# Rotary attention: the second-pass scores of two heads in two adjacent PSUM banks, with one exponential for both

**Profile.** One profiled execution on the slowest core, in us unless ns is written; L12 is line 12 of the kernel. 1 busy time (PEld: TensorE's weight loads), 2 busy tenths in 40 slices (PEclk: granted clock), 3 DMA queues, 4 the chain that ended last, 5 costly groups with the idle time before them and its releaser, 6 DMA issues. The chain is left out here.

```text
span 1879.1 us, 41474 instructions
## 1 busy us (share of the span) xinstructions
PE 1793.7 (95%) x13817; PEld 1002.2 (53%) x13817; DVE 1328.2 (71%) x4097; ACT 1154.0 (61%) x2671; POOL 614.0 (33%) x955
## 2 busy tenths in 40 slices
PE   6799999999988889999999999999999999999998
PEld 3323333333334456666666666666666666666643
DVE  6778888888827766666676676676676766666754
ACT  5438778778873356666666666566666666666522
POOL 6613223322332233333333333333333333333311
PEclk9769999999999999999999999999999999999999
DMA  4501111111101110010110100100100100100011
GB/s 123 155 1 45 32 38 45 39 31 45 28 27 45 51 43 24 27 41 23 34 33 23 38 30 23 38 30 23 38 29 23 40 27 23 45 23 23 30 40 40
DMA packets 61864, 71.17 MB, mean 38 GB/s; under 512 B 8098, under 2 KB 50882, under 8 KB 61734
## 3 DMA queue, kind: packets, MB, share of 16 engines
q1 hardware_dynamic: 61318, 68.49, 11.8%
q10 hardware_dynamic: 416, 1.25, 0.2%
HBM read 36.84 MB, written 11.56 MB: 26 GB/s over the span
## 5 line engine op out<-in xcount | busy, mean ns | idle before, releaser
L1461 POOL TENSOR_SCALAR room<-room,b_rden 128x768 f32<-128x768 f32 (+7 forms) x512 | 376.5, 748 | 745.6 <-DVE b_rden L1549 742.2
L1541 DVE CUSTOM_DVE_ANT_0 room<-ps,band 128x768 f32<-128x768 f32 (+7 forms) x512 | 386.9, 756 | 184.4 <-PE ps L1651 132.3
L1493 ACT ACTIVATE room<-room,b_neg_max 128x768 f32<-128x768 f32 (+7 forms) x512 | 398.6, 779 | 65.8 <-DVE b_neg_max L1545 60.9
L710 DVE TENSOR_REDUCE row_max<-ps 128x1 f32<-128x512 f32 (+4 forms) x768 | 369.6, 548 | 66.1 <-PE ps L771 64.3
L1504 ACT COPY probsT<-ps 128x512 f32<-128x512 f32 (+3 forms) x384 | 203.9, 531 | 277.8 <-PE ps L1662 277.6
L1662 PEld LDWEIGHTS ps<-identf,room 128*128 128x128 f32 x2304 | 262.4, 141 | 197.7 <-issue 118.8
L673 ACT ACTIVATE probs<-ps 128x512 f32<-128x512 f32 (+3 forms) x768 | 324.5, 507 | 63.2 <-PE ps L793 54.8
L1662 PE MATMUL ps<-identf,room 128*128 128x128 f32 x2304 | 351.1, 279 | 2.1 <-ACT probsT L1504 2.0
L1651 PE MATMUL ps<-pair_qk 64*128 64x512 f32 (+3 forms) x1536 | 318.9, 520 | 4.6 <-DVE b_max L1541 4.4
L771 PE MATMUL ps<-stack 64*128 64x128 bf16 (+3 forms) x1152 | 204.4, 287 | 8.2 <-DVE row_max L710 7.1
L1559 DVE COPY probsT<-ps 128x512 f32<-128x512 f32 (+3 forms) x384 | 188.2, 490 | 17.9 <-PE ps L1662 16.8
(11 more groups left out here) (175 smaller groups left out, 1725.0 us busy)
## 6 DMA issues: line engine op xcount, KB each, us to landing
batch_xT<-x_normT SPq DMA_DIRECT2D x33, 512.0 KB, 2.9
band<-bias_rows_dram SPq DMA_DIRECT2D x64, 128.0 KB, 2.1
stack<-qk_parts_dram SPq DMA_DIRECT2D x64, 96.0 KB
qk_parts_dram<-room SPq DMA_DIRECT2D x6, 768.0 KB, 4.9
stack<-qk_parts_dram SPq DMA_DIRECT2D x64, 64.0 KB
bias_rows_dram<-bias_rows_once_dram SPq DMA_DIRECT2D x16, 192.0 KB, 3.6
w_pair<-L_attn_b_Wq SPq DMA_DIRECT2D x33, 64.0 KB, 1.9
w_pair<-L_attn_b_Wk SPq DMA_DIRECT2D x33, 64.0 KB, 2.0
```

Source lines behind the costliest of these rows:

```text
L710: ins = dve.reduce_max(mx[:, kind, (h % 2) * 2 + h // 2, qt:qt + tiles], src, AX.X)
L1461: pool.tensor_scalar(p, p, rden[:, t % SLOTS, h:h + 1], 1.0, ALU.mult, ALU.mult).then_inc(norm_done, 1)
L1493: act.activation(p, p, ACT.Exp, bias=mneg[:, t % SLOTS, h:h + 1], scale=1.0 / HD_B, accum_out=den[:, t % SLOTS, h:h + 1]).then_inc(exp_don ...
L1541: dve.tensor_tensor_reduce(out=sc[:, slot, h, 0:w], in0=psS[h][:, 0:w], in1=band[par][:, h, T - w:T], scale=1.0, scalar=LOW, op0=ALU.add, ...
```

**Starting point.**

| | before |
|---|---|
| median of 3 runs | 1881.56 us (1877.53 to 1884.18) |
| profiled execution, its own time | 1880.88 us |
| its span | 1879.1 us |
| mean granted TensorE clock, share of full speed | 0.979 |
| busy over the span: PE, DVE, ACT, POOL | 95%, 71%, 61%, 33% |
| busy from 300 to 400 us (rotary attention): PE, DVE, ACT, POOL | 97.19, 85.26, 80.42, 30.45 us |
| granted clock from 300 to 400 us | 1.00 |

**Reference program.**

```python
def attn_a(x, Wqkv, Wo, bo):            # x: (4, 1024, 128)
    q, k, v = split_heads(x @ Wqkv)     # each (4, 16, 1024, 8)
    q = rope(q); k = rope(k)
    att = einsum('bhqd,bhkd->bhqk', q, k) * 8 ** -0.5
    att = softmax(where(causal, att, -inf))
    out = einsum('bhqk,bhkd->bhqd', att, v)
    return merge_heads(out) @ Wo + bo
x = x + attn_a(layernorm(x), ...)
x = x + ffn(layernorm(x), ...)
x = x + attn_b(layernorm(x), ...)
x = x + ffn(layernorm(x), ...)
```

**Modification.** A step's four heads become two pairs. The scores of a pair go into two adjacent banks, and one exponential of 2 x up to 512 elements reads both. The ring has two places of two banks instead of four of one; a transposed output or maximum now takes a whole place of two banks. The order in a step becomes: pair, place, place, pair, place, place, product. The accumulator of the weighted values moves from bank 6 to bank 2, the last transposed output to bank 7. The semaphores count pairs. The first pass, the zeroing and the product with the values are the same.

```diff
-RING_2 = 4
+RING_2 = 2
-IN_A_STEP = (0, "place", 1, "place", 2, "place", 3, "place", "product")
+IN_A_STEP = (0, "place", "place", 1, "place", "place", "product")
...
-            order += [("scores", u * (G4 * STEPS) + G4 * s + h) for h in range(G4)]
+            order += [("scores", (u * STEPS + s) * 2 + x) for x in range(2)]
...
-        psS = [bank(7), bank(0), bank(1), bank(2)]
+        psS = [bank(6, 2), bank(0, 2)]
         ps1 = [bank(RING + n) for n in range(RING)]
-        psO = bank(6)
+        psO = bank(2)
+        psLast = bank(7)
...
-                        wait_alone(pool, exp_done, u * (G4 * STEPS) + (G4 * s + 2 * x + 2), g.seen_pool)
+                        wait_alone(pool, exp_done, (u * STEPS + s) * 2 + (x + 1), g.seen_pool)
...
-                    for h in range(G4):
-                        act.wait_ge(s2_done, u * (G4 * STEPS) + (G4 * s + h + 1))
-                        if h == 0 and not (first and s < 3):
+                    for x in range(2):
+                        n = (u * STEPS + s) * 2 + x
+                        act.wait_ge(s2_done, n + 1)
+                        if x == 0 and not (first and s < 3):
                             act.wait_ge(pv_done, u * STEPS + (s - 2))
-                        act.activation(pt[s % 3][:, h, off:CH], ring("scores", u * (G4 * STEPS) + G4 * s + h)[:, off:CH], ACT.Exp,
-                                       scale=float(HD_A) ** -0.5).then_inc(exp_done, 1)
+                        act.activation(pt[s % 3][:, 2 * x:2 * x + 2, off:CH], ring("scores", n).rearrange("p (k q) -> p k q", k=2)[:, :, off:CH],
+                                       ACT.Exp, scale=float(HD_A) ** -0.5).then_inc(exp_done, 1)
...
-            def scores2(u, i, s, h):
+            def scores2(u, i, s, x):
                 qc, kt, off = SECOND_PASS[s]
-                n = u * (G4 * STEPS) + G4 * s + h
+                n = (u * STEPS + s) * 2 + x
                 ring_free("scores", n)
-                pe.matmul(ring("scores", n)[:, off:CH], k_side(i, h)[:, kt * P:(kt + 1) * P], q_side(i, h)[:, qc * CH + off:(qc + 1) * CH],
-                          start=True, stop=True).then_inc(s2_done, 1)
+                for k in range(2):
+                    h = 2 * x + k
+                    ins = pe.matmul(ring("scores", n)[:, k * CH + off:(k + 1) * CH], k_side(i, h)[:, kt * P:(kt + 1) * P],
+                                    q_side(i, h)[:, qc * CH + off:(qc + 1) * CH], start=True, stop=True)
+                ins.then_inc(s2_done, 1)
...
-                    pe.wait_ge(exp_done, u * (G4 * STEPS) + G4 * (s + 1))
+                    pe.wait_ge(exp_done, (u * STEPS + s) * 2 + 2)
```

More of the change, by code:

```diff
@@ L564, in half @@
                 if not (isinstance(u, int) and u + 3 >= UNITS):
-                    sp.wait_ge(s2_done, G4 * STEPS * (u + 1))
+                    sp.wait_ge(s2_done, 2 * STEPS * (u + 1))
                     load_stack(sp, g, u + 3, i)
@@ L649, in o_back @@
                     act.wait_ge(o_norm, n)
-                act.copy(o_raw[:, :, :, :], (ring("out", n) if n < 2 * UNITS - 1 else psS[0]).rearrange("p (t j w) -> p t j w", t=TPC, j=G4)[:, :, :, 0:VW]).then_inc(o_in, 1)
+                act.copy(o_raw[:, :, :, :], (ring("out", n)[:, 0:CH] if n < 2 * UNITS - 1 else psLast).rearrange("p (t j w) -> p t j w", t=TPC, j=G4)[:, :, :, 0:VW]).then_inc(o_in, 1)
             def o_evac(n, pv):
@@ L882, in _ @@
             weighted(UNITS - 1, (UNITS - 1) % 3, STEPS - 1, False)
-            pe.wait_ge(exp_done, UNITS * G4 * STEPS)
+            pe.wait_ge(exp_done, UNITS * STEPS * 2)
             pe.wait_ge(o_in, 2 * UNITS - 1)
-            o_transposed(2 * UNITS - 1, psS[0])
+            o_transposed(2 * UNITS - 1, psLast)
 def ffn_buffers(nc, g, second, c, room, hidden_room):
```

**Predicted.** The prediction took VectorE to set the pace in most rotary attention steps and TensorE in the two mask steps a unit. Mask steps' 0.5 us less 0.2 us won, times 16 units, gave 5 us more: 1886 us, range 1865 to 1906 us.

**After the run.** The kernel needs nearly the same time, 0.38% more.

| | before | after |
|---|---|---|
| median | 1878.38 us (18 runs) | 1887.38 us (18 runs) |
| ratio after to before, 95% interval | | 1.0038 [1.003, 1.0045] |
| profiled execution, its own time | 1880.88 us | 1884.08 us |
| its span | 1879.1 us | 1882.3 us |
| busy over the span: PE, DVE, ACT, POOL | 1793.7, 1328.2, 1154.0, 614.0 us | 1787.4, 1329.6, 1124.2, 611.6 us |

The change makes the kernel slower by 0.38%, about 7 us (1880 x 0.0038). The means of the runs, 1880.0 and 1887.2 us, lie that far apart. The medians lie 9 us apart, since ten of the 18 runs before are at 1876.9 to 1878.5 us and the other eight at 1880.7 to 1884.7 us. The profiled execution of the changed kernel is the fastest of its 18, so its span shows less than 7 us.

A forecast was written before the change was run, and what follows sets the result against it.

The forecast's parts named there:

- the likeliest case: Whole kernel: 1886 us, slower by 5 us.
- the side given the highest chance: Whole kernel: slower, chance 0.40, against 0.33 for within 0.3% and 0.27 for faster.
- The mask steps cost 0.25 us more each: Rotary attention, two steps a unit: one head of the second pair has no tile beside it; 0.5 us a unit lost.
- ScalarE's fixed costs: Rotary attention: 24 of 48 exponentials' fixed costs a unit go, 2.2 us of ScalarE, almost all off the path.
- 0.2 us a unit of ScalarE's saved time come back in the short steps: Rotary attention, where product, scores and exponential wait for each other: 0.2 us a unit won.
- The coarser ring: Rotary attention: same four banks, transposes take two, exponentials stay ahead of TensorE; counted as nothing.
- the sum is the same for all 16 units: Rotary attention: the net loss of 0.5 - 0.2 us a unit was multiplied by 16.
- Slower by 5 us in sum: Whole kernel: (0.5 - 0.2) x 16 = 5 us more, giving 1886 us.
- The strongest other way: Rotary attention: half of ScalarE's 2.2 us returns each unit, 18 us less, about 1872 us; faster had chance 0.27.

The follow-up runs named there:

- the three other timed kernels: The changed kernel with heads and places in turn in all steps (ratio 1.0027), in the mask steps alone (1.0004), in those plus steps 2 and 6 (1.0011).

**Why the prediction was right in its time, and where a term was off.**

The forecast was 1886 us, 0.24% slower, as the likeliest case; measured were 1887.38 us as the median and a ratio of 1.0038 [1.003, 1.0045], within the stated range and on the side given the highest chance. That the two times lie 1.4 us apart is partly luck: the forecast started from 1881.56 us, the median of 3 runs, where 18 runs gave 1878.38 us, and it added 5 us where the change costs about 7 us.

The stage has 16 units of four heads with 12 steps each. A step has the second-pass scores of its four heads, four tiles of the first pass in between, and a product with the values. In two steps a unit, the mask steps, each first-pass tile has a matmul of the causal mask ahead of it.

**The main cause of the outcome is TensorE's order in the two steps a unit that have mask matmuls: the second-pass scores of two heads are issued next to each other instead of one ahead of each first-pass tile.** Undoing the order in those two steps alone, with pairs, merged exponentials and coarse ring everywhere else as changed, brought a unit from 27.88 us to 27.47 us (27.37 us before the change), each of the two steps from 4.11 us back to 3.90 us, and the ratio to 1.0004 [0.9993, 1.0014].

Point by point:

- *The mask steps cost 0.25 us more each, as the two heads of a pair run beside each other and no longer one beside each tile.* Right: 0.21 us each. One distance between mask matmuls grew from 0.65 to 0.87 us. Taking the mask matmuls out of both kernels made the difference in the second of these steps vanish (2.70 us in both); in the first 0.18 us stayed (2.78 and 2.96 us), which fits a later start of VectorE in the step ahead. The forecast took its 0.25 us from a gap read as 0.32 us between a mask and what follows it; the lines that it names give 0.33 us.
- *ScalarE's fixed costs were 2.2 us a unit and nearly all off the path.* Right in kind, over-sized: its busy time fell by 30 us over the kernel, 1.9 us a unit, and its waits for TensorE from 200 to 500 us grew from 28.6 to 47.5 us. A merged call of 1024 elements saved about 0.06 us (four calls of 512 took 2.06 us, two of 1024 take 1.94 us), and a column cost 0.83 ns ((1.94 - 0.66) us over 2 x 768 columns). The Trainium skill, "ScalarE: Activation LUTs", section "What ACT_TABLE_LOAD costs", gives 0.833 ns an element; by that, the trace agrees.
- *0.2 us a unit of ScalarE's saved time come back in the short steps.* This term was wrong in sign: the ten steps without masks together take 0.10 us more. The merge itself gave 0.11 us back where both kernels issue heads in pairs (27.99 to 27.88 us a unit), half of what was forecast. What the forecast left at nothing, without saying so, is the cost of the order in those ten steps: with the order alone changed they take 0.20 us more. Of steps 2 to 6, step 3 alone gained, 1.29 to 1.19 us. One place where a pair costs is where VectorE stands idle until the first tile behind the transposed outputs: that tile now comes behind two heads' matmuls, 0.11 us later in step 2 and 0.18 us later in step 6. The 0.11 us fit the 0.10 us left with masks, and both together the 0.28 us left without masks; a direct test, heads and places in turn in those two steps as well, did bring VectorE's restart in step 2 forward, but the step after it grew from 1.19 to 1.38 us (a unit of 27.65 us instead of 27.47 us). So what makes up the 0.10 us is argued from rows and not shown.
- *The coarser ring (two places of two banks instead of four of one) counts for nothing, and the sum is the same for all 16 units.* The ring was never changed by itself. Together with the merged exponential it fits the first half as long as TensorE issues heads in pairs: a unit is 0.11 us shorter (27.99 to 27.88 us), not longer. With heads and tiles in turn the two together make a unit 0.29 us longer (27.37 to 27.66 us); whether the ring or the exponential that waits for its second head does that stays open. The second half did not hold: in the last two units, in whole or in part without first-pass tiles, the change gives back 0.37 and 0.27 us.
- *Slower by 5 us in sum.* Up to the last product of the rotary attention the traces show 552.9 us before and 558.1 us after, 5.2 us. That this meets the forecast is luck. The net loss per unit was 0.51 us instead of 0.3 us, 6.6 us over the thirteen whole units behind the first; the last two units, of which one has first-pass tiles in part and one has none, give back 0.64 us; and 0.8 us were won ahead of those units. The mask steps, at 0.42 us a unit instead of 0.5 us, exist in 14 of the 16 units. The 0.8 us are what is left of a lead of 1.3 us at the second product of the first unit (126.39 us before, 125.13 us after). There the granted clock rose from the lower to the upper level at 126.9 us before, after 54.6 us at the lower level, and at 124.2 us after, after 51.2 us. The lead is then likely one of the clock, which no run tested; without it the change costs about 6.5 us.
- *The strongest other way, ScalarE's chain setting more of the steps, 1872 us.* It did not happen: no more than 0.11 us a unit came back where 1.1 us would have, and VectorE's uninterrupted run of 25 maxima, which reaches through four steps and more, took 8.64 us in both kernels.

From the last product to the end it is 1326.2 us in the profiled run before and 1324.2 us in the one after, so this end of the two traces also favours the changed kernel, and the granted clock moves with it: see the last section. Runs at the same mean granted clock are a fairer pair. At 0.979 the kernel before took 1880.9 us (mean of 7 runs timed beside the experiments) and the changed one 1887.6 us (16 of its 18 runs), 6.7 us apart. That agrees with the 6.5 us above and with the measured 0.38%.

**What to carry to other kernels.**

Merging two instructions on an engine that does not set the pace mostly gives that engine idle time (here at most 0.11 of 1.9 us a unit came back), while the order that the merge brings on the pacing engine is paid for (0.62 us a unit by itself); cost that order first. Where matmuls of 64 rows stand between matmuls of 128 rows, as scores and tiles do between the masks here, each gap wants one of either partition half, since a pair beside a tile leaves one with nothing beside it (0.22 us for such a pair here). A merged consumer wants its producers next to each other and the producers' engine may want them apart, so choose step by step: the old order in the two mask steps alone brought the ratio from 1.0038 to 1.0004. That is level with the kernel before and no gain over it; and the old order in two more steps made a unit longer again (27.47 to 27.65 us).

**What the runs showed of the hardware that was not expected.**

The granted clock drops to half near 1780 us, behind work that the change leaves alone, for a length that differs from trace to trace. The view by stretches (last columns: granted clock, DMA share, GB/s), 1780 to 1800 us, before, then after, then the order alone:

```profile
1780.00:1800.00 20.00, 15.56 (x46) 7.76 (x46) 9.59 (x23) 3.67 (x5) 4.51 (x4) 0.74 0.04 14
```
```profile
1780.00:1800.00 20.00, 15.23 (x86) 8.73 (x86) 10.32 (x30) 4.74 (x7) 4.37 (x5) 0.83 0.08 30
```
```profile
1780.00:1800.00 20.00, 15.23 (x127) 10.19 (x125) 11.91 (x40) 7.52 (x15) 6.42 (x7) 0.81 0.05 17
```

The two levels are 2.4 and 1.2 GHz. The traces' clock records have 10.2 us at the lower one there before, 6.8 us after, and 13.7 us in the kernel with only the order changed (part of it behind 1800 us, and 3.4 us more near 564 us). The rest of the kernel behind the last product took 1326.2, 1324.2 and 1329.2 us in these; in the three other timed kernels 6.8, 6.8 and 13.7 us at the lower level went with 1324.4, 1324.3 and 1327.2 us, and the changed kernel without mask matmuls, with no such stretch, took 1321.3 us. Each kernel has one trace, so that kernel and execution aren't told apart here; but the mean granted clock of the changed kernel's 18 runs is 0.979 to 0.981, with 1887.6 us as the mean at 0.979 and 1884.3 us in the one run at 0.981. So a single profile of such a kernel can be off by 2 to 3 us, a third or more of the effect studied; what lengthens the stretch at the lower level stays open. The lengths of the units, equal within 0.01 us from unit to unit, were the sharper measure.
